# Cross-attention on one core: first loads and the first two units' projections in another order

## What was changed

- On SyncE's queue the query weights of layer 0 are asked for ahead of S0_k; on ScalarE's queue vip is asked for ahead of v.
- The assumed landing times (LANDED) are other ones, and v and vip are told apart.
- Unit 0 projects its pieces in the order K 0, K 1, K 2, V 1, V 2, V 0, and unit 1 in the order V 1, V 2, K 0, K 1, V 0, K 2. V 1 and V 2 of unit 0 wait for vip alone.
- The load of x for units 2 to 7 is cut in two: units 2 and 3 come behind unit 0's packs as before, units 4 to 7 and the output weights behind unit 1's packs.
- The planned duration of the DVE steps "rows" is 1.2 in place of 2.1 us.

The diff, without the hunks that only replace PIECES[layer(u)] by pieces(u):

```diff
--- before.py
+++ after.py
@@ -73,6 +73,12 @@
     [("K", 0), ("K", 1), ("K", 2), ("V", 0), ("V", 1), ("V", 2), ("G", 0), ("G", 1), ("G", 2)],
 ]
 
+
+FIRST_PIECES = [
+    [("K", 0), ("K", 1), ("K", 2), ("V", 1), ("V", 2), ("V", 0)],
+    [("V", 1), ("V", 2), ("K", 0), ("K", 1), ("V", 0), ("K", 2)],
+]
+
 GRAM = [0, 371, 371 + 243]
 GRAM_W = 371 + 243 + 115
 
@@ -86,6 +92,10 @@
     return u % B
 
 
+def pieces(u):
+    return FIRST_PIECES[u] if u < len(FIRST_PIECES) else PIECES[layer(u)]
+
+
 def second_half(l):
 
     return 2 * HALF - MAIN[l]
@@ -218,7 +228,7 @@
 
     steps = []
     if s + 1 < UNITS:
-        fill = [(p, part) for p in range(len(PIECES[layer(s + 1)])) for part in range(parts_of(s + 1, p))]
+        fill = [(p, part) for p in range(len(pieces(s + 1))) for part in range(parts_of(s + 1, p))]
         steps += [(k / len(fill), "kv", s + 1, n) for k, n in enumerate(fill)]
         if s % 2:
             steps += [(0.40 if s < 0 else 0.36, "Q", (s + 1) // 2, 0), (0.42 if s < 0 else 0.41, "Q", (s + 1) // 2, 1)]
@@ -365,7 +375,7 @@
 
 ISSUED = {"SP": 16.0, "ACT": 8.5}
 LOADED = {"SP": 17.0, "ACT": 20.0, "POOL": 20.0}
-LANDED = {"kip": 9.4, "k": 11.0, "q": 16.0, "v": 17.0, "vip": 19.0, "context": 20.0, "small_k": 14.5}
+LANDED = {"kip": 7.8, "k": 9.6, "q": 12.8, "small_k": 16.2, "vip": 19.4, "v": 21.4, "context": 23.6}
 
 
 def make_plan():
@@ -406,12 +416,12 @@
         if u < 2:
             context = None
         else:
-            p = len(PIECES[layer(u - 2)]) - 1
+            p = len(pieces(u - 2)) - 1
             context = add("ACT", "L", u, 0, 0.5, slots[u - 2], [("PE", "kv", u - 2, (p, parts_of(u - 2, p) - 1))],
                           moves=3.2)
         weights = past("SP", "W", l, WEIGHTS[l] - 1) if batch(u) == 0 else None
         packs = []
-        for p, (kind, i) in enumerate(PIECES[l]):
+        for p, (kind, i) in enumerate(pieces(u)):
 
             if kind == "K":
                 clear = [past("SP", "k", u - 1, (packs_at(u - 1, i), len(KPARTS) - 1)), past("POOL", "k", u - 1, piece_at(u - 1, i))]
@@ -420,7 +430,7 @@
             for part in range(parts_of(u, p)):
                 last = pe("kv", u, (p, part), kv_us(u, p, part), [context, weights] + clear)
                 if u == 0:
-                    plan.begin[last] = LANDED["vip" if kind == "V" else "k" if part == 2 or i == 2 else "kip"]
+                    plan.begin[last] = LANDED[("vip" if i else "v") if kind == "V" else "k" if part == 2 or i == 2 else "kip"]
                 elif u == 1:
                     plan.begin[last] = LANDED["context"]
                 if part == 0:
@@ -462,8 +472,8 @@
             plan.takes[q] = "misc"
             if u == 0:
                 plan.begin[q] = LANDED["q"]
-            elif u == 2:
-                plan.steps[q][4].append(("SP", "x", 0, 0))
+            elif u == 2 or u == 4:
+                plan.steps[q][4].append(("SP", "x", 0, u // 2 - 1))
             one = follow("ACT", "q1", pair, part, [0.5, 0.41][part], [q, past(queue_of(u - 1, 1), "q", u - 1, LAST_Q)])
             rest = follow("DVE", "q1", pair, part, [0.55, 0.42][part], [one, past("DVE", "q2", pair - 1, part)])
             plan.leaves[rest] = q
@@ -482,9 +492,12 @@
 
             for k in range(2):
                 for n in range(4):
-                    add("DVE", "rows", k, n, 2.1, slots[0] + 20.0 + 42.0 * k + 5.0 * n, [("DVE", "segments", 0, 0), ("DVE", "q2", 0, 1)])
-            for kind, us, at, moves in (("left", 2.6, 55.0, 4.0), ("Sv", 1.2, 60.0, 5.4), ("x", 2.6, 65.0, 3.5), ("WO", 1.3, slots[1] + 20.0, 1.5)):
+                    add("DVE", "rows", k, n, 1.2, slots[0] + 20.0 + 42.0 * k + 5.0 * n, [("DVE", "segments", 0, 0), ("DVE", "q2", 0, 1)])
+            for kind, us, at, moves in (("left", 2.6, 55.0, 4.0), ("Sv", 1.2, 60.0, 5.4), ("x", 2.6, 65.0, 1.3)):
                 add("SP", kind, 0, 0, us, at, [packs[-1], packed[1]], "later", moves=moves)
+        if u == 1:
+            for kind, n, us, moves in (("x", 1, 2.6, 2.4), ("WO", 0, 1.3, 1.5)):
+                add("SP", kind, 0, n, us, slots[1] + 20.0, [packs[-1]], "later", moves=moves)
         for n in range(TWOS):
             s = pe("s", u, n, 0.316, [packed[n // 8], packs[n // 8], ring("s", u * TWOS + n - 1)])
             us = sum(0.15 + 2 * (t1 - t0) / 960 for t0, t1 in SEGS[l]) + 0.17 * (small_groups(u) > 0)
@@ -655,7 +668,7 @@
     setup(0)
     for u in range(UNITS):
         if u == 1:
-            add("SP", "WQ", 1, 0, 1.8, slots[5] + 20.0, [("SP", "x", 0, 0)], "load", moves=2.0)
+            add("SP", "WQ", 1, 0, 1.8, slots[5] + 20.0, [("SP", "x", 0, 1)], "load", moves=2.0)
             add("SP", "WO", 1, 0, 1.2, slots[6] + 20.0, [("SP", "WO", 0, 0)], "load", moves=1.5)
         if u in (3, 5):
             setup(u // 2)
@@ -922,8 +935,8 @@
             load_w("L0_k", WA["k"], w0_in["k"])
             sp.dma_start(CS[:, :, :, :],
                          ins["ctx_small"].rearrange("(k p) g n -> p k g n", p=128)).then_inc(tokens_in, 16)
+            load_q(0)
             load_w("S0_k", WS["S0_k"], small_in[0])
-            load_q(0)
             sp.dma_start(IDN[:, :], ins["ident"]).then_inc(ident_in, 16)
             sp.dma_start(IPM[:, :], ins["image_rows"]).then_inc(marks_in, 16)
 
@@ -988,7 +1001,7 @@
                 elif kind == "left":
                     load_left()
                 elif kind == "x":
-                    load_x(2, B, x_rest)
+                    load_x(4 if n else 2, B if n else 4, x_in[1 + n])
                 elif kind == "WS":
 
                     sp.wait_ge(xs_ready, u + 1)
@@ -1061,13 +1074,13 @@
                 if kind == "g":
                     pe.wait_ge(z_ready, CHUNKS * (u - L3) + n + 1)
                     return
-                what, i = PIECES[layer(u)][n]
+                what, i = pieces(u)[n]
                 if what == "K":
                     pe.wait_ge(k_rest, 3 * u + i + 1)
                 elif what == "G":
                     pe.wait_ge(g_ready, 3 * (u - L3) + i + 1)
                 else:
-                    pe.wait_ge(v_ready, NT * u + i + 1)
+                    pe.wait_ge(v_ready, NT * u + [w for w, _ in pieces(u)[:n + 1]].count("V"))
 
             def misc_free(use):
                 if MISC_BEFORE[use] is None:
@@ -1109,14 +1122,14 @@
 
             def kv_piece(u, p, part):
                 l, ct = layer(u), CT[u % 2]
-                kind, i = PIECES[l][p]
+                kind, i = pieces(u)[p]
                 dst = KVB[BANK["kv", u, p]]
                 if part == 0:
                     if p == 0:
                         pe.wait_ge(ctx_in[u % 2], 16 * (u // 2 + 1))
                     if u == 0:
 
-                        for name in {"K": ["kip"], "V": ["v", "vip"]}[kind]:
+                        for name in ["kip"] if kind == "K" else ["vip"] if i else ["vip", "v"]:
                             pe.wait_ge(w0_in[name], 16)
                     elif batch(u) == 0 and p == 0:
                         pe.wait_ge(w_in[l], 16 * len(W[l]))
@@ -1192,7 +1205,7 @@
                 if u == 0:
                     pe.wait_ge(pads_zeroed, 2)
                 if l == 0:
-                    pe.wait_ge(x_first if b == 0 else x_rest, 64)
+                    pe.wait_ge(x_in[min(b // 2, 2)], 64)
                 else:
                     pe.wait_ge(x_ready, 2 * (pair - B // 2) + 2)
                 misc_free(("Q", pair, part))
@@ -1481,10 +1494,10 @@
                 act.dma_start(dst[:, :, :], ins[name].rearrange("(k p) c -> p k c", p=128)).then_inc(s, 16)
 
             load_ctx(0)
-            load_x(0, 2, x_first)
+            load_x(0, 2, x_in[0])
             load_v("S1_k", WS["S1_k"], small_in[0])
+            load_v("L0_vip", WA["vip"], w0_in["vip"])
             load_v("L0_v", WA["v"], w0_in["v"])
-            load_v("L0_vip", WA["vip"], w0_in["vip"])
             load_ctx(1)
 
             def setup_copy(i, n):
```

More of the change, by code:

```diff
@@ L108, in piece_base @@
 def piece_base(u):
-    return sum(len(PIECES[layer(v)]) for v in range(u))
+    return sum(len(pieces(v)) for v in range(u))
 def two_segments(u):
@@ L192, in parts_of @@
 def parts_of(u, p):
-    kind, i = PIECES[layer(u)][p]
+    kind, i = pieces(u)[p]
     if kind == "K" and i == 2:
@@ L270, in tile_modes @@
     if kind == "kv":
-        what, i = PIECES[layer(u)][n[0]]
+        what, i = pieces(u)[n[0]]
         if what == "K" and i == 2 or what == "V" and i == 0 and two_segments(u):
@@ L520, in piece_at @@
     def piece_at(u, i):
-        return PIECES[layer(u)].index(("K", i)) if u >= 0 else -1
+        return pieces(u).index(("K", i)) if u >= 0 else -1
     def past_small(engine, kind, u):
@@ L538, in unit_back @@
             ready = follow("POOL", "w", u, 0, 0.8, [loaded, past_small("PE", "P", u), ("POOL", "const", 0, 0)], then=6.0)
-        values = [("ACT", "v", u, p) for p, (kind, _) in enumerate(PIECES[l]) if kind == "V"][-1]
+        values = [("ACT", "v", u, p) for p, (kind, _) in enumerate(pieces(u)) if kind == "V"][-1]
```

(8 more changed lines are left out.)

## What the kernel has to compute

```python
def _L0_xattn_ref(...):
    residual = hidden_states
    q = _heads(hidden_states @ to_q_w)
    h_txt = _sdpa(q, _heads(ehs_txt @ to_k_w), _heads(ehs_txt @ to_v_w))
    h_obj = _sdpa(q, _heads(ehs_obj @ to_k_object_w), _heads(ehs_obj @ to_v_object_w))
    h_oth = _sdpa(q, _heads(ehs_oth @ to_k_others_w), _heads(ehs_oth @ to_v_others_w))
    h_ip = _sdpa(q, _heads(ehs_ip @ to_k_ip_w), _heads(ehs_ip @ to_v_ip_w))
    out = _merge(h_txt) + _merge(h_obj) + _merge(h_oth) + _merge(h_ip)
    return out @ to_out_w + to_out_b + residual
```

## Where the time went without the edit

| | before |
|---|---|
| measured time, median of 3 | 1253.28 us |
| the profiled execution's own time | 1251.85 us |
| its span in the profile | 1250.0 us |
| mean granted TensorE clock | 0.993 |
| TensorE (PE) busy | 1215.7 us, 97% |
| VectorE (DVE) busy | 710.1 us, 57% |
| ScalarE (ACT) busy | 455.2 us, 36% |
| GpSimd (POOL) busy | 216.8 us, 17% |
| DMA traffic | 110.33 MB, mean 88 GB/s |

### One profiled run, no edit

The page is one execution under the profiler, slowest core; times in us unless marked ns, Lnnn a source line. Parts: engine busy times, 40 slices in busy tenths (PEclk is TensorE's granted clock), DMA queues, the critical chain, the costliest instruction groups (busy, mean ns, idle before and its releaser), DMA issues.

```text
span 1250.0 us, 29447 instructions
## 1 busy us (share of the span) xinstructions
PE 1215.7 (97%) x11784; PEld 857.8 (69%) x11784; DVE 710.1 (57%) x1826; ACT 455.2 (36%) x879; POOL 216.8 (17%) x396
## 2 busy tenths in 40 slices
PE   8889999999999999999999999999999999999998
PEld 6567777777776777777777777766566666655655
DVE  2556656666656666555555555546555655555553
ACT  2254344444444444453444433323232313131232
POOL 2211111111111111010100000022232322222231
PEclk9999999999999999999999999999999999999899
DMA  7974533444443533444344433311130303020000
GB/s 235 200 203 110 133 93 86 111 105 116 124 113 91 143 95 88 104 120 100 76 112 113 100 92 80 79 35 50 41 83 18 84 6 98 15 51 2 14 2 10
DMA packets 153768, 110.33 MB, mean 88 GB/s; under 512 B 96040, under 2 KB 153564, under 8 KB 153632
## 3 DMA queue, kind: packets, MB, share of 16 engines
q1 hardware_dynamic: 122816, 75.76, 25.6%
q10 hardware_dynamic: 30528, 32.38, 9.0%
q0 software_dynamic: 288, 0.31, 0.1%
HBM read 46.34 MB, written 1.35 MB: 38 GB/s over the span
## 4 chain that ended last, share of the span: by engine, by line
PE 89%; DMA 3%; DVE 2%; issue 2%; ACT 2%; ACTq 1%; POOL 1%; SPq 0%; POOLq 0%; DVEq 0%
PE kv L1315 15%; PE kv L1162 12%; PE kv L1145 11%; PE scores L1217 8%; PE o_acc L1300 8%; PE scores_t L1265 8%; PE misc L1177 6%; PE kv L1137 4%; PE kv L1168 3%; PE kv L1156 3%; PE kv L1151 2%; PE misc L1183 2%; PE o_acc L1297 2%; PE scores_t L1357 2%; PE misc L1242 1%
## 5 line engine op out<-in xcount | busy, mean ns | idle before, releaser
L1564 ACT ACTIVATE probs<-scores_t 128x448 f32<-128x448 f32 (+1 forms) x336 | 234.8, 704 | 332.1 <-PE scores_t L1265 319.4
L1822 DVE TENSOR_REDUCE neg_max<-scores 112x2 f32<-112x154 f32 (+2 forms) x480 | 304.7, 662 | 45.7 <-PE scores L1217 45.3
L1315 PE MATMUL kv<-probs,gram 128*128 128x448 f32 (+1 forms) x480 | 202.2, 553 | 0.0
L1265 PEld LDWEIGHTS scores_t<-q_packed,k_packed 100*128 100x128 bf16 (+3 forms) x1920 | 128.6, 110 | 66.3 <-issue 31.2
L1217 PE MATMUL scores<-k_packed,q_packed 96*112 96x375 bf16 x640 | 159.6, 331 | 5.9 <-DVE neg_max L1822 4.4
L1265 PE MATMUL scores_t<-q_packed,k_packed 100*128 100x112 bf16 (+3 forms) x1920 | 150.6, 215 | 8.3 <-ACT probs L1564 4.3
L2086 POOL TENSOR_TENSOR k_parts<-k_rest,k_parts 128x367 bf16<-128x367 f32 (+3 forms) x96 | 71.0, 740 | 378.3 <-ACT k_parts L1464 375.2
L2126 POOL TENSOR_TENSOR gp<-gp 128x448 f32<-128x448 f32 x79 | 89.8, 1137 | 264.8 <-DVE gp L1883 264.8
L1883 DVE TENSOR_TENSOR gp<-kv,probs 128x448 f32<-128x448 f32 (+1 forms) x120 | 74.9, 624 | 102.0 <-PE kv L1315 101.3
L1315 PEld LDWEIGHTS kv<-probs,gram 128*128 128x128 f32 (+1 forms) x480 | 84.4, 186 | 68.9 <-issue 63.6
L1819 DVE COPY small_scores<-scores 112x16 f32<-112x16 f32 (+1 forms) x240 | 40.4, 168 | 151.2 <-PE scores L1217 148.1
(11 more groups left out here) (194 smaller groups left out, 1484.2 us busy)
## 6 DMA issues: line engine op xcount, KB each, us to landing
k_packed<-k_parts SPq DMA_DIRECT2D x192, 187.5 KB, 3.6
ctx<-in_ctx ACTq DMA_DIRECT2D x32, 750.0 KB, 5.0
q_packed<-q_parts SPq DMA_DIRECT2D x180, 56.0 KB, 2.0
k_packed<-k_parts SPq DMA_DIRECT2D x192, 23.5 KB, 2.7
k_packed<-k_parts SPq DMA_DIRECT2D x192, 23.4 KB, 2.5
q_packed<-q_parts SPq DMA_DIRECT2D x186, 14.0 KB, 1.8
small_v_rep<-small_v ACTq DMA_DIRECT2D x16, 128.0 KB
wb_k<-in_S_k SPq DMA_DIRECT2D x3, 640.0 KB, 4.7
```

Of the source, the lines that this page charges most:

```text
L1265: last = mm(ST[which][0:r, j * SQ:(j + 1) * SQ], KP[u % 3][0:XROWS, h, 128 * c:128 * c + r], QP[u % 3][0:XROWS, h, :], start=True, stop=True)
L1315: m = mm(dst[0:r, 0:4 * SQ], GM[u % 3][j][0:rj, 128 * (i - j):128 * (i - j) + r], PT[gn % 3][0:rj, j, :], start=(j == 0), stop=(j == i))
L1564: nc.scalar.activation(PT_ALL[0:r, places[0]:places[-1] + 1:max(1, places[-1] - places[0]), c, :], ST_ALL[0:r, used[0]:used[-1] + 1, 0:4 * ...
L1822: last = v.tensor_reduce(MX[:, s * H + h:s * H + h + 2], SB_[0:SQ, :, t0:t1], AX.X, ALU.max, negate=True)
```

## Timing with the edit

About level: a run takes 0.22% more time than it did.

The change made the kernel slower: 1256.46 us (1253.03 to 1260.15, 20 runs) against 1254.44 us (1250.83 to 1256.32, 20 runs), ratio 1.0022 with a 95% interval of 1.0012 to 1.0031, that is 1.5 to 3.9 us. (The ratio is estimated from all runs; the medians are 2.0 us apart.)

What follows compares the result with a forecast made beforehand. TensorE was taken to bound the steady state, leaving only its idle time in the first 80 us to win: 3.4 + 1.3 + 1.0 - 1.2 = 4.5 us off 1253.3, about 1248.8 us, range 1244.0 to 1253.0 us.

Steps and rivals of the forecast that it cites:

- The 2.4 us wait for the small keys: Before the query weights, TensorE waits 2.4 us for wb_v; ready work was to fill most of this hole.
- the clock dip at 15 to 20 us: Granted clock averages 0.74 over 3.70 busy us of TensorE; removing this was to save about 1.0 us.
- Queries projected earlier let the first scores start sooner: Queries projected about 6 us sooner start packs sooner; the first scores' 1.3 us wait for q_packed should go.
- The waits for the left tokens and for k_rest: TensorE's waits of 2.3 and 2.5 us, put down to queues behind packs, were to shrink by about 1 us.
- 1.2 us for new waits: Allowance against the gains: value pieces now come when vip lands and unit 1 is reordered, costing 1.2 us.
- The sum of 4.5 us: Net gain claimed from TensorE's idle time in the first 80 us: 3.4 + 1.3 + 1.0 - 1.2 us.
- The way to the other side: Packs meet weight loads to 20 us, first scores no sooner, more waits: about 1256 us; slower by over 0.2%: chance 0.08.

Runs made afterwards that it cites:

- the first trace: Profile of the changed kernel, unaltered, in one execution of 1253.03 us; its median of 20 runs is 1256.46 us, the kernel before's 1254.44 us.
- the second trace: The changed kernel profiled once more, with nothing altered: 1255.56 us, a single execution.

## Looking back

### Why the prediction was wrong

The prediction said 4.5 us faster; the kernel became 0.22% slower (interval 0.12 to 0.31%), 2.0 us by the medians. Forecast and result lie 6.5 us apart.

The main cause is one wait that the change did not move forward but back, and into which the whole lead went. VectorE computes a box mask of the second layer early, and in its order the mask stands ahead of k_rest, the remainder of unit 2's first key piece; only when it is taken is the bank free that TensorE needs for unit 2's third key piece. The mask waits until GpSimd has loaded eight small constants, and that load begins only behind unit 1's third key piece. The change put this piece last in unit 1, so the load began at 53.98 in place of 47.43 us and the mask at 70.10 in place of 68.71 us. TensorE arrived 6.4 us sooner and waited 9.2 in place of 2.5 us. The larger part of this is the lead itself: had the mask stayed at 68.71 us, the wait would still have been about 7.8 us (an estimate, 9.2 less the 1.4 us by which the mask moved). With the mask alone moved back in VectorE's order, the changed kernel took 0.9973 of the kernel before (0.9955 to 0.9990), about 6 us less than with the change as it was, or most of the 6.5 us; with the constants alone loaded earlier, 0.9973 as well (0.9956 to 0.9990); with unit 1's old order put back, 0.9989 (0.9973 to 1.0005).

Point by point:

- *The 2.4 us wait for the small keys and the clock dip at 15 to 20 us go, 3.4 us.* Right in the main: the wait fell to 0.2 us, with a new one of 1.0 us for the query weights ahead of it, and the granted clock rose from 0.74 to 1.00 there. The dip was priced at 1.0 us; it lasted 3.41 us at half the clock, 17.42 to 20.83 us, so its cost was nearer 1.7 us. That it went is in part luck: with this part of the old order unaltered the clock was 1.00 there in one of three traces, and with the new order 0.66 in one of five.
- *Queries projected earlier let the first scores start sooner, 1.3 us.* Wrong. The queries did come 4.8 us sooner (14.86 against 19.65 us), but the first scores began at 35.81 us against 35.76 us. GpSimd's third part of unit 0's keys waits for the split small keys, which were ready at 24 us in both kernels, so the key packs went out no sooner (27.1 against 26.9 us); TensorE waited 1.6 us for k_packed in place of 1.3 us for q_packed.
- *The waits for the left tokens and for k_rest, 4.8 us together, shrink by about 1 us.* This is the step that failed. The first went altogether; the second was put down to a queue behind the packs alone. Such a queue was one of its two ends: ScalarE stood at the load of the small values, whose store waits behind unit 1's packs, and the change did bring that load forward, from 69.76 to 64.05 us. The other end was VectorE at the mask, which waits for the constants and not for a pack, and it came 1.4 us later (70.10 in place of 68.71 us): the wait that was to shrink grew to 9.2 us. The trace of the kernel before showed it: VectorE waited 2.3 us for boxes until 68.7 us. That there were two shows in the kernel before with the mask alone moved, where nothing was won (1.0014, 0.9999 to 1.0030).
- *1.2 us for new waits.* Mis-sized: the one wait grew by 6.7 us, and took the whole lead.
- *Gains ahead of that wait.* The sum of 4.5 us was about right: TensorE came to the wait 6.4 us sooner in the first trace and 4.3 us sooner in the second. Up to there, over the same matmuls, the first had 2.5 us less idle and 3.9 us less busy time, most of the latter in two stretches that the kernel before ran at half clock (17.4 to 20.8 and 51.6 to 55.0 us).
- *The way to the other side, about 1256 us: packs run into the weight loads, the first scores start no sooner, and the new order waits at more places.* The time came out near it (1256.46 us), and the first scores did start no sooner, but by luck: what held them was the split small keys, and the lead was lost not at many places but at one.

Behind the long wait the kernel pays once more. While TensorE stood idle for 9.2 us, the granted clock fell to its lower level (1.2 GHz) and stayed there for 10.2 us (67.5 to 77.7 us), and unit 2's third key piece took 2.77 in place of 1.51 us, the next value piece some 0.6 us more. The Trainium skill ("TensorE: Matmul & The Clock Gate", Part 1: The HAM clock gate) says that an idle TensorE falls to 1.2 GHz and comes back with sustained work; the trace agrees, and with the mask moved the clock stays at 1.00 there.

What stays open: at the first transposed scores the two traces of the changed kernel are 0.6 and 2.5 us behind the kernel before, the measured medians 2.0 us. The wait thus explains why nothing was won; why the kernel is slower is shown only in part. The first trace is of an execution of 1253.03 us, the fastest of the twenty, so it cannot show what the median one loses. The spread between executions comes at least in part from stretches at the lower clock that fall differently in each: the second trace has one of 6.8 us from 35.0 to 41.8 us, and the first, 0.4 us ahead of the kernel before at 1245 us, ends 1.2 us behind it, with the lower level for 3.4 us in that last stretch. The part of the change that moves activations and output weights behind unit 1's packs was not tried alone. GpSimd took 13.3 to 14.8 us to issue the eight constants in the five traces with it and 17.8 to 18.5 us in the three without, which may be due to it.

### What to carry to other kernels

Before a gain in an early stretch is booked, follow the chain to the place where the engines next meet, and ask what ends the wait there: a wait of 2.5 us can be the visible end of a much later arrival, and whatever is won ahead of it turns into more waiting. Look there for a second wait that ends at nearly the same time, since taking away one of the two won nothing here. In an engine's fixed order look for a step that nobody needs yet (here a mask of a later layer) standing ahead of one on the critical path. And when pieces are put in another order, look for what hangs on "the last piece" of the old order.

### What was not expected of the hardware

Eight small loads issued by GpSimd took it 13.4 us (53.98 to 67.37 us), 8.8 us of it in two gaps of 5.06 and 3.73 us in which it waited for nothing that the profile shows; in the kernel before it was 17.9 us with gaps of 6.42 and 6.88 us. The plan had booked 6 us for them. What GpSimd waits for in the gaps stays open. A transfer of 8.8 KB, the packing of the maxima, took 3.67, 4.42, 4.70, 5.16 and 6.80 us in five kernels, while the DMA share was 0.64, 0.88, 1.10, 0.74 and 1.10; so how full the DMA engines are does not settle it alone.
